# Combining the expert results of layer 3: six of sixteen token tiles taken from VectorE, weighted by ScalarE and added by GpSimd

**Profiler page.** The page is one execution under the profiler, slowest core; times in us unless marked ns, Lnnn a source line. Parts: engine busy times, 40 slices in busy tenths (PEclk is TensorE's granted clock), DMA queues, the critical chain, the costliest instruction groups (busy, mean ns, idle before and its releaser), DMA issues. The chain is left out here.

```text
span 1723.4 us, 30330 instructions
## 1 busy us (share of the span) xinstructions
PE 1410.8 (82%) x8345; PEld 893.4 (52%) x8346; DVE 1121.2 (65%) x2590; ACT 781.4 (45%) x2323; POOL 561.3 (33%) x540
## 2 busy tenths in 40 slices
PE   4999995467759978699989999977994599987993
PEld 3566553245534434376446666644662366654662
DVE  3788887788748855432756899966336588865224
ACT  2676663345440024442106777733440488853331
POOL 2111110578747522374001111102436200002661
PEclk8999998698889969799997999998997699998997
DMA  7000001400010022297400000411443100231224
GB/s 263 8 9 9 9 3 44 155 1 0 0 50 0 0 79 71 63 307 246 132 29 10 10 9 9 153 35 59 130 115 92 39 25 24 64 132 62 84 83 159
DMA packets 84232, 119.51 MB, mean 69 GB/s; under 512 B 9533, under 2 KB 64640, under 8 KB 83648
## 3 DMA queue, kind: packets, MB, share of 16 engines
q1 hardware_dynamic: 73552, 90.58, 16.2%
q0 software_dynamic: 10608, 28.07, 5.6%
HBM read 87.15 MB, written 32.37 MB: 69 GB/s over the span
## 5 line engine op out<-in xcount | busy, mean ns | idle before, releaser
L534 ACT ACTIVATE l0a_prob<-l0a_ps_s,l0a_neg_max 128x128 f32<-128x128 f32 x512 | 140.7, 422 | 78.4 <-DVE l0a_neg_max L409 78.4
L534 ACT ACTIVATE l2a_prob<-l2a_ps_s,l2a_neg_max 128x128 f32<-128x128 f32 x512 | 140.6, 424 | 55.8 <-DVE l2a_neg_max L409 55.8
L889 ACT ACTIVATE l3a_prob<-l3a_ps_s,l3a_neg_max 128x256 f32<-128x256 f32 x256 | 104.3, 482 | 31.1 <-DVE l3a_neg_max L812 29.5
L189 POOL TENSOR_TENSOR ln_rstd<-ln_var_eps,minus_half 128x16 f32<-128x16 f32 x8 | 23.4, 2919 | 261.1 <-POOLq L153 234.9
L409 DVE TENSOR_REDUCE l0a_neg_max<-l0a_ps_s 128x4 f32<-128x512 f32 x128 | 81.9, 683 | 37.7 <-PE l0a_ps_s L627 37.5
L409 DVE TENSOR_REDUCE l2a_neg_max<-l2a_ps_s 128x4 f32<-128x512 f32 x128 | 82.1, 683 | 13.5 <-PE l2a_ps_s L627 13.4
L380 POOL TENSOR_TENSOR l2a_k_head<-l2a_kT,head_of_row 128x512 f32<-128x512 f32 x32 | 32.6, 1040 | 178.1 <-ACT l2a_kT L515 178.1
L812 DVE TENSOR_REDUCE l3a_neg_max<-l3a_ps_s 128x2 f32<-128x512 f32 x128 | 84.2, 681 | 8.2 <-PE l3a_ps_s L940 8.0
L1534 PE MATMUL l1a_ps_y<-l1a_kv,l1a_tap 128*128 128x512 f32 x192 | 84.2, 602 | 3.7 <-POOL l1a_kv L1506 3.7
L417 DVE COPY l0a_probT<-l0a_ps_t 128x512 f32<-128x512 f32 x128 | 82.1, 683 | 5.0 <-PE l0a_ps_t L636 4.9
L417 DVE COPY l2a_probT<-l2a_ps_t 128x512 f32<-128x512 f32 x128 | 82.0, 681 | 4.3 <-PE l2a_ps_t L636 4.2
(11 more groups left out here) (463 smaller groups left out, 3598.5 us busy)
## 6 DMA issues: line engine op xcount, KB each, us to landing
l1f_w_gu<-in_l1f_w_gu SPq DMA_DIRECT2D x32, 352.0 KB, 5.9
expert_results<-zeros SPq DMA_DIRECT2D x1, 8320.0 KB, 26.0
l1f_got<-expert_results SPq DMA_DIRECT2D x16, 512.0 KB, 4.3
expert_results<-l2f_y_sb SPq DMA_DIRECT2D x47, 128.0 KB, 1.7
l1f_w_d<-in_l1f_w_d SPq DMA_DIRECT2D x32, 176.0 KB
l2f_w_gu_all<-in_l2f_w_gu SPq DMA_DIRECT2D x1, 4096.0 KB, 14.2
l3f_w_gu_all<-in_l3f_w_gu SPq DMA_DIRECT2D x1, 4096.0 KB, 13.3
l3f_got<-expert_results SPq DMA_DIRECT2D x16, 256.0 KB, 5.7
```

The source lines that it names most:

```text
L534: last = act.activation(prob[4 * c + j][:, r * P:r * P + P], ps_s[j][:, r * P:r * P + P], ACT.Exp, bias=neg_max[:, j, r:r + 1])
L889: last = act.activation(prob[4 * c + j][:, m * D:m * D + D], ps_s[j][:, m * D:m * D + D], ACT.Exp, bias=neg_max[:, j, m:m + 1])
```

**Timings so far.**

| | before |
|---|---|
| time, median of 3 runs | 1724.68 us (1723.19 to 1731.84) |
| profiled execution, its own time | 1725.2 us |
| its span | 1723.4 us |
| PE busy | 1410.8 us, 82% |
| DVE busy | 1121.2 us, 65% |
| ACT busy | 781.4 us, 45% |
| POOL busy | 561.3 us, 33% |
| VectorE's additions in the last stage | 32, first at 1704.2 us, last at 1720.3 us |
| loads of results in the last stage | 16, first issued at 1701.5 us, last at 1713.6 us |

**Task.**

```python
def _L3_ffn_ref(x, gate_kernel, wi_0, wi_1, wo):
    TOP_K = 2
    gate_logits = jnp.einsum('bsd,de->bse', x, gate_kernel)
    top_k_weights, top_k_indices = jax.lax.top_k(gate_logits, TOP_K)
    top_k_weights = jax.nn.softmax(top_k_weights.astype(jnp.float32), axis=-1).astype(x.dtype)
    combine_w = jnp.sum(jax.nn.one_hot(top_k_indices, E, dtype=x.dtype) * top_k_weights[..., None], axis=-2)
    h0 = jnp.einsum('bsd,edm->bsem', x, wi_0)
    h1 = jnp.einsum('bsd,edm->bsem', x, wi_1)
    h = jax.nn.silu(h0) * h1 * combine_w[..., None]
    out = jnp.einsum('bsem,emd->bsd', h, wo)
    return out
...
x = x + _L3_ffn_ref(_layernorm(x, axis=-1), L3_ffn_gate_kernel, L3_ffn_wi_0, L3_ffn_wi_1, L3_ffn_wo)
```

**Modification.** For six token tiles of the last stage (1, 4, 7, 9, 12, 14) ScalarE multiplies each of the two loaded results by the token's weight, in place in `got`. GpSimd then adds the two products to x, with a drain between. VectorE skips these tiles and does the other ten as before. The SyncE queue's waits for an added tile go to the counter of whichever engine adds it; the order of loads and stores is kept. In the other layers the list of such tiles is empty.

```diff
+        side = (1, 4, 7, 9, 12, 14) if final else ()
+        got_scaled, added_aside = sem("got_scaled"), sem("added_aside")
+
+        def wait_added(eng, t):
+            if t in side:
+                eng.wait_ge(added_aside, side.index(t) + 1)
+            else:
+                eng.wait_ge(added, t + 1 - sum(n < t for n in side))
...
                     if t >= NG:
-                        sp.wait_ge(added, t - (NG - 1))
+                        wait_added(sp, t - NG)
...
                 for t in range(B - NG, B):
-                    sp.wait_ge(added, t + 1)
+                    wait_added(sp, t)
                     sp.dma_start(core.out[t], core.xt(t)).then_inc(core.x_out, 16)
...
                 for j in range(NT - BEHIND, NT):
                     put_results(j)
+                for n, t in enumerate(side):
+                    pool.wait_ge(got_scaled, n + 1)
+                    pool.tensor_tensor(core.xt(t), core.xt(t), got[t % NG][:, 0, :], ALU.add)
+                    pool.drain()
+                    pool.tensor_tensor(core.xt(t), core.xt(t), got[t % NG][:, 1, :], ALU.add).then_inc(added_aside, 1)
                 return
...
                 for t in range(with_results, until):
+                    if t in side:
+                        continue
                     dve.wait_ge(got_in[t % NG], (t // NG + 1) * 16 if push else got_before[t % NG] + (t // NG + 1) * 16 * K)
...
             over_ring(act, expert_tile, NT, RING)
+            for t in side:
+                act.wait_ge(got_in[t % NG], (t // NG + 1) * 16)
+                for k in range(K):
+                    last = act.activation(got[t % NG][:, k, :], got[t % NG][:, k, :], ACT.Copy, scale=weight[:, t, k:k + 1])
+                last.then_inc(got_scaled, 1)
```

**Predicted.** The prediction took VectorE and the equally full DMA engines to bound the last 22 us. At most 0.6 us to win, against the moved tiles' longer way and a late refill, gave about +0.5 us: 1725.0 us, range 1722.0 to 1728.0 us.

**Effect.** Run time stayed within half a per cent, up by 0.34%.

| | before | after |
|---|---|---|
| time, median of 42 runs each | 1728.45 us | 1734.80 us |
| ratio to before, with 95% interval | | 1.0034 (1.0020 to 1.0047) |
| span of the profiled execution | 1723.4 us | 1731.5 us |
| first load of results issued | 1701.52 us | 1703.71 us |
| from there to the end, "the tail" | 21.9 us | 27.8 us |

By the ratio the kernel is slower by 0.0034 x 1728 = 5.9 us, with an interval from 3.5 to 8.1 us. The tails of the two profiled executions, one of each kernel, differ by 5.9 us too, so the loss lies behind the first load. The other 2.2 us between the two spans lie ahead of the tail, where the computation is the same and the profiled executions of this document scatter: their first load is issued at 1701.5 to 1718.3 us. So tails are compared from their first load on.

The account below looks back on a forecast made before the run.

Parts of the forecast that it names:

- The DMA engines are just as full as VectorE, so at most 0.6 us can be won: Last 22 us: VectorE's additions and DMA traffic both run full; VectorE lags the last data by only 0.6 us.
- A side tile takes near 3 us with drain and semaphores: Moved tile in the tail: two ScalarE operations and two GpSimd additions, 2.75 us, near 3 us, against VectorE's 0.96 us.
- the sum: Net change at the kernel's end from possible gain, longer way of moved tiles and held-back refill: about +0.5 us.
- Tile 1 holds back the first refill by 1 to 2 us, which the waiting loads mostly cover: Load queue in the tail: its first refill waits 1 to 2 us for tile 1, mostly covered by waiting loads.

**Why the kernel became slower, and where the prediction failed.**

The main cause: the drain between GpSimd's two additions of token tile 1 is the first drain behind the scatters that GpSimd issued as indirect DMAs, and it took 7.2 us where later ones took 0.8 us. Tile 1 is second in the order in which the SyncE queue refills the ring, so the queue waited 6.9 us for it, the loads under way ran out, and the DMA engines stood still for 3 us. With one more drain put ahead of that work, in the shadow of the first loads, the ratio to the kernel before was 1.0006 (0.9995 to 1.0016) instead of 1.0034 (1.0020 to 1.0047). With tile 1 alone moved it was 1.0032 (1.0020 to 1.0044). With a semaphore in place of the drains between additions it was 1.0035 (1.0023 to 1.0047): tile 1 was done at once, and the long drain came at the very end of the kernel.

- **"The DMA engines are just as full as VectorE, so at most 0.6 us can be won": the runs agree.** None was faster than the kernel before. With the long drain out of the way (paid early, or with VectorE adding ScalarE's products) the kernel took 1.0006 and 1.0010 times the time before, both intervals holding 1. The tail, from the first load to the end, was 22.7 and 22.1 us against 21.9 us. With the drain paid early VectorE had six tiles less to add and waited more: 2.7 us for loads after its first one had landed, against 0.8 us before. How much could be won at best no run measured.
- **"A side tile takes near 3 us with drain and semaphores": this step failed.** It allowed about 0.25 us for drain and semaphores together. The first drain took 7.2 us, 6.45 us of it after the addition that it waits for. Tile 1 took 9.0 us, from ScalarE's start at 1707.15 us to the end of GpSimd's second addition at 1716.12 us. Tiles 4 and 7, weighted by ScalarE meanwhile, waited behind it and took 6.9 and 6.2 us. Only tiles 9, 12 and 14 took the 2.6 us that the step is about; tile 14 went from 1725.81 to 1728.38 us. A drain is in no busy row, and the sum was made of busy rows. The trace before had one on the same engine behind the last scatter, 7646 ns at the end of the block, which cost nothing there, since GpSimd had nothing else to do; the prediction left it out.
- **"Tile 1 holds back the first refill by 1 to 2 us, which the waiting loads mostly cover": right mechanism, wrong size.** The load of tile 9, which takes tile 1's buffer, was issued 5.2 us behind the first load before (1706.73 us) and 12.4 us behind it after (1716.15 us), 7.2 us later. The loads under way covered it up to 1713.6 us; then nothing was left to move. This is how one late tile became the loss of all: from there to the last load the queue took 1.01 us a tile instead of 1.14 us, and so won back only 0.8 us.
- **The sum, from the traces.** The last load was issued 6.45 us later behind the first than before (18.50 against 12.05 us). From it to VectorE's last tile took 4.65 us instead of 6.30 us: that load landed in 4.6 us instead of 5.8 us, and VectorE no longer came 0.5 us late to it: -1.65 us. That tile's two additions took 1.81 us instead of 0.96 us: +0.85 us. The last store and the end took 2.83 us instead of 2.57 us: +0.26 us. Together 5.9 us.
- **What was not foreseen** and is small: VectorE's additions got slower beside GpSimd's, the 0.85 us above.

The time of 1725.0 us was forecast from a kernel before at 1724.68 us, a change of +0.3 us; the prediction's own sum was +0.5 us. The measured change is +5.9 us. It is still within 0.5%, which the prediction held for nearly certain, but the sum and its reasons did not lead there. Part of the distance between 1725.0 and 1734.8 us is no effect of the change: with 42 executions instead of 3 the median of the kernel before rose by 3.8 us to 1728.45 us, above the top of the stated range. What the drain does in its 6.45 us was not found out.

**What to carry to other kernels.**

A drain on GpSimd behind 64 to 79 indirect DMAs was a term of 5.3 to 6.5 us in this kernel, and it fell to the first drain behind them, be it the kernel's own or that of a block's end. Put it where the engine has time, before it gets work on the path; a semaphore in its place only moved the bill to the end of the block. Before work goes to an idle engine, look at its drains in the trace too: they are in no busy row.

And where a ring is refilled in a fixed order, one early tile on a slow way can hold back all later ones: tile 1 alone cost 5.4 us of tail. No run moved a late tile alone; the long drain would then have come near the end of the kernel, and the run with the semaphores shows that it costs there too.

**What the runs showed of the hardware.**

- The first GpSimd drain behind indirect DMAs took 7.2 to 7.6 us in this stage in all six kernels: 7646 ns started 2.4 us ahead of the first load, with the last scatter still to be issued, 7212 ns where GpSimd had already been idle for 5.6 us, and 7284 ns at the very end of the kernel. The lengths differ by the operations that were still to be done when the drain's row starts. Counted from the end of GpSimd's last operation it is 6.4 to 6.5 us in all six. Being idle before did not shorten it, and it was as long with the DMA engines quiet as with them full. So it neither pays down while the engine waits nor is it a wait for the loads.
- Two more stages of the kernel before end with such a drain. In the layer before, its row is 13.5 us long, but it starts while gathers are still being issued, and it ends 6.5 us behind the last of them:

```profile
1338.81 0.95 POOL L1868 DMA_INDIRECT l2f_got<-expert_results,l2f_from_slot  x1 [0.30 <-issue]
L153 POOLq DRAIN  x1: 13547/13547/13547, 1332.7 to 1332.7; - x1
```

  In the second layer it ends 5.3 us behind the last scatter:

```profile
806.60 0.98 POOL L1840 DMA_INDIRECT expert_results<-l1f_y_sb,l1f_to_row  x1 [0.73 <-DVE l1f_y_sb L2084]
L153 POOLq DRAIN  x1: 6505/6505/6505, 806.4 to 806.4; - x1
```

  The three stages have 78, 79 and 64 indirect DMAs by their rows. That would fit about 0.08 us for each, an estimate from these three points; no run varied the count.
- Without indirect DMAs the same instruction is short. Four other blocks of the kernel before end with a GpSimd drain behind plain additions or products, and it ends 0.1 us behind the last of them, as here:

```profile
1111.50 2.04 POOL L380 TENSOR_TENSOR l2a_k_head<-l2a_kT,head_of_row 128x512 f32<-128x512 f32 x2 [11.85 <-ACT l2a_kT L515]
L153 POOLq DRAIN  x1: 2105/2105/2105, 1111.5 to 1111.5; - x1
```

- Two events at one time are not cause and effect. An 8 KB instruction packet started at 1715.3 us, as the drain ended. With a semaphore in the drain's place the same instruction had no wait, and with tile 1 alone moved the packet came at 1712.9 us, 0.6 us ahead of the drain's end. The kernel before has such a packet between 1712 and 1714.5 us, where no GpSimd instruction was due; whose code it is, the traces don't say.
- VectorE's weighted addition took up to 941 ns while GpSimd added, against at most 486 ns with GpSimd out of the way. The Trainium skill, "SBUF — State Buffer", section "Who interferes with whom", says that a VectorE instruction with two inputs in SBUF contends with a GpSimd instruction that reads SBUF; the traces agree, since the weighted addition reads the loaded result and x, both in SBUF, and slowed only beside GpSimd's additions.
